# An exponential placed ahead of the gelu on ScalarE

### What does this kernel compute?

```python
sim = jnp.einsum('bhwie,bhwje->bhwij', bq, bk2) * QK_SCALE
sim = jnp.where(mask, -jnp.finfo(sim.dtype).max, sim)
attn = jax.nn.softmax(sim, -1)
out = jnp.einsum('bhwij,bhwje->bhwie', attn, bv2)
...
hg = xn @ W1 + b1
a, gate = jnp.split(hg, 2, -1)
return a * jax.nn.gelu(gate, approximate=False) @ W2 + b2
```

### Which lines change?

The exponential of a unit is issued one step earlier in the loop (`E_LAG` 8 in place of `P_LAG` 9), at the end of the step. It comes behind the step's last copies and ahead of the gelu; where a step has no gelu and the next no split of weights at its head, the order of ScalarE's instructions stays as it was. At the head of step 2 of the first body of a layer the split of the value weights now stands behind the exponential.

```diff
-V_LAG, M_LAG, T_LAG, P_LAG, A_LAG, O_LAG, WO_LAG = 2, 6, 7, 9, 10, 10, 12
+V_LAG, M_LAG, T_LAG, E_LAG, P_LAG, A_LAG, O_LAG, WO_LAG = 2, 6, 7, 8, 9, 10, 10, 12
...
                         high_weights(layer, 1, (2,))
-                    if live(unit(g, n, P_LAG), NUNITS):
-                        u, s = unit(g, n, P_LAG), slot(n, P_LAG, 2)
-                        act.wait_ge(subbed, u + 1)
-                        nc.scalar.activation(dsub[:, s, :], dsub[:, s, :], ACT.Exp, scale=8.0).then_inc(expd, 1)
                     if layer is not None and b == 0 and n == 0:
...
                     gate_copy(g, b, layer, n, 1)
+                    if live(unit(g, n, E_LAG), NUNITS):
+                        u, s = unit(g, n, E_LAG), slot(n, E_LAG, 2)
+                        act.wait_ge(subbed, u + 1)
+                        nc.scalar.activation(dsub[:, s, :], dsub[:, s, :], ACT.Exp, scale=8.0).then_inc(expd, 1)
                     if n == 1 and live(g - 3, BODIES):
                         act.wait_ge(gate_copied, (g - 2) * NFC)
                         nc.scalar.activation(gate[:, :, :].rearrange("p a b -> p (a b)"), gate[:, :, :].rearrange("p a b -> p (a b)"), ACT.Gelu).then_inc(gelu_done, 1)
```

### What does the profiler show before the change?

How to read it: one execution, slowest core, us unless ns; L and a number is a source line. 1 busy time by engine, 2 the same in 40 slices (tenths; PEclk the granted TensorE clock), 3 DMA queues, 4 the chain that set the end, 5 groups by cost and what they waited for, 6 DMA issues and landing times.

```text
span 3511.2 us, 158490 instructions
## 1 busy us (share of the span) xinstructions
PE 3240.8 (92%) x64656; PEld 2541.7 (72%) x64656; DVE 2815.1 (80%) x6588; ACT 2640.8 (75%) x4953; POOL 2879.3 (82%) x2552
## 2 busy tenths in 40 slices
PE   3899998999998999999999999999999999999968
PEld 2677777777777777777777777777777777777735
DVE  7778888878878877888887788888788887887746
ACT  4677877777787778777877878787787777778635
POOL 4999888888988888898888889888888888898500
PEclk9999999999999999999999999999999999999989
DMA  3122322222322222232222232222222222222201
GB/s 88 50 64 68 85 71 63 69 65 63 86 76 54 77 64 63 74 81 60 73 68 65 70 80 73 55 77 65 67 78 69 61 69 64 68 70 63 73 16 39
DMA packets 169997, 235.39 MB, mean 67 GB/s; under 512 B 44486, under 2 KB 65476, under 8 KB 169284
## 3 DMA queue, kind: packets, MB, share of 16 engines
q1 hardware_dynamic: 169284, 225.30, 24.4%
HBM read 21.75 MB, written 2.10 MB: 7 GB/s over the span
## 4 chain that ended last, share of the span: by engine, by line
PE 53%; DVE 19%; issue 14%; ACT 11%; POOL 2%; ACTq 0%; DVEq 0%; DMA 0%; POOLq 0%
PE ps L464 12%; PE ps L471 11%; PE ps L588 8%; PE ps L512 7%; PE ps L551 4%; PE ps L490 4%; PE ps L524 4%; DVE t L925 3%; DVE smax L1110 3%; ACT qk L705 3%; DVE roots L951 2%; DVE dsub L1114 2%; DVE gate L1016 2%; ACT L731 2%; DVE bst L880 1%
## 5 line engine op out<-in xcount | busy, mean ns | idle before, releaser
L1198 POOL TENSOR_TENSOR qk<-qk,rot 128x512 f32<-128x512 f32 x768 | 990.1, 1289 | 120.0 <-DVE t L925 116.4
L1201 POOL TENSOR_TENSOR qk<-qk,t 128x512 f32<-128x512 f32 x768 | 986.1, 1284 | 69.4 <-DVE t L925 9.5
L925 DVE TENSOR_TENSOR t<-ps,rot 128x512 f32<-128x512 f32 x768 | 527.7, 687 | 393.2 <-ACT qk L705 382.8
L1211 POOL TENSOR_TENSOR qk<-qk,roots 128x512 f32<-128x512 f32 x768 | 792.0, 1053 | 6.7 <-DVE roots L997 6.7
L766 ACT ACTIVATE pT<-ps 128x512 f32<-128x512 f32 x384 | 229.9, 599 | 536.7 <-PE ps L471 536.7
L464 PE MATMUL ps<-wqkv_hi,xh 128*128 128x512 f32 x1152 | 568.0, 493 | 58.3 <-ACT qT L740 44.3
L934 DVE TENSOR_REDUCE roots<-sq 128x8 f32<-128x512 f32 x768 | 521.8, 679 | 0.0
L708 ACT ACTIVATE sq<-qk 128x512 f32<-128x512 f32 x768 | 485.1, 632 | 24.4
L705 ACT ACTIVATE qk<-ps 128x512 f32<-128x512 f32 x768 | 456.7, 595 | 61.4 <-PE ps L464 61.3
L471 PE MATMUL ps<-ident,qk 128*128 128x128 f32 x3072 | 462.2, 273 | 15.3 <-POOL qk L1211 12.5
L471 PEld LDWEIGHTS ps<-ident,qk 128*128 128x128 f32 x3072 | 379.7, 141 | 129.8 <-POOL qk L1211 16.8
(11 more groups left out here) (117 smaller groups left out, 6028.3 us busy)
## 6 DMA issues: line engine op xcount, KB each, us to landing
vw<-v_sb SPq DMA_DIRECT2D x1152, 128.0 KB
vw<-v_sb SPq DMA_DIRECT2D x768, 64.0 KB, 2.1
wqkv_raw<-L_ffn_Wqkv SPq DMA_DIRECT2D x36, 256.0 KB, 3.4
qk<-L_attn_X SPq DMA_DIRECT2D x16, 256.0 KB, 2.9
wo_sb<-L_ffn_Wo SPq DMA_DIRECT2D x6, 512.0 KB, 4.0
out<-t SPq DMA_DIRECT2D x8, 256.0 KB, 2.3
w_raw<-L_ffn_W SPq DMA_DIRECT2D x6, 341.0 KB, 3.3
w_sb<-L_ffn_W SPq DMA_DIRECT2D x12, 57.0 KB
```

The source lines that it names most:

```text
L925: nc.vector.tensor_tensor(t2[:, s, kind, :].rearrange("p (h a d) -> p h a d", a=2, d=DH // 2), x, sin, ALU.mult).then_inc(rotated, 1)
L1198: nc.gpsimd.tensor_tensor(x, x, cos, ALU.mult).then_inc(cos_done, 1)
L1201: nc.gpsimd.tensor_tensor(y, y, t2[:, s, kind, :], ALU.add).then_inc(summed, 1)
L1211: nc.gpsimd.tensor_tensor(x, x, r, ALU.mult).then_inc(normed, 1)
```

### How long did it take before?

| | |
|---|---|
| time, median of 3 runs | 3510.87 us |
| profiled execution: time, span | 3513.07 us, 3511.2 us |
| TensorE matmul busy | 3240.8 us (92%) |
| GpSimd busy | 2879.3 us (82%) |
| VectorE busy | 2815.1 us (80%) |
| ScalarE busy | 2640.8 us (75%) |
| chain that ended last | PE 53%, DVE 19%, issue 14%, ACT 11%, POOL 2% |
| mean granted TensorE clock | 0.983 |

### Did it help?

About level: a run takes 0.45% less time than it did.

The changed kernel takes 3495.36 us, the median of 4 runs (3493.99 to 3499.34), beside 3511.97 us for the kernel before on the same chip. The ratio is 0.9955 with a 95% interval of 0.994 to 0.9969: faster by 16.6 us, about 0.35 us in each of the 47 bodies that load a table for the gelu. The profiled execution's span is 3494.5 us at a mean granted clock of 0.984 (0.983 before).

The account below looks back on a forecast made before the run. The prediction took TensorE to bound the kernel on average, but ScalarE where the change acts, with VectorE setting the pace afterwards. 46 bodies times 0.65 us is 30 us, so 3511 less 30 gives 3481 us, range 3450 to 3506.

Parts of the forecast that it names:

- ScalarE sets the pace at the gelu, and what follows comes 1.28 us earlier.: Behind the gelu: with the exponential's table load moved one step later, copies of qk and qT should come 1.28 us earlier.
- The table load, now at the end of step 2, keeps the next copy of qk where it was.: At that step's end: the load blocks ScalarE, so neither the qk copy nor VectorE's chain to o_sb comes earlier.
- From there 0.65 us of 1.28 remain, since the product with the gate no longer waits for TensorE.: Behind o_sb: VectorE's product with the gate, after 0.66 us of waiting before, follows at once; about 0.65 us remain.
- VectorE sets the pace from there, so 0.65 us carry into each body.: From the product with the gate on: VectorE sets the pace, so 46 times 0.65 us gives 30 us.
- The strongest way to the other side: Load amid copies delays next step's qk copy and queries: some 0.3 us lost per body, 3525 us; slower by over 0.2%: 0.05.
- the forecast of 30 us: Whole kernel: 46 bodies each keep 0.65 us of the moved table load's 1.28 us, 3511 less 30 is 3481 us.
- That all of 1.28 us could hold, 59 us: Whole kernel: the case in which each body keeps the full 1.28 us of the moved load, 59 us in all.

### Why the prediction held, and two of its terms did not

**The main cause.** The exponential ahead of the gelu lets ScalarE load the exponential's table one step later, behind the copies of qk and qT for which VectorE and TensorE stood waiting. With that load put back right behind the gelu, and the exponential left ahead of it, the kernel took 3514.75 us, no faster than before. Most of the gain was then lost on VectorE: a 128 x 4 addition of the layer-norm statistics (line 886) came to start inside a GpSimd instruction, and took 1064 ns in the median where it had taken 165. With that addition in a form that does not wait for GpSimd, a reduction of one input, the changed kernel took 3455.19 us, 56.8 us less than the kernel before beside it; as it stands it is 16.6 us faster.

The forecast was 3481 us with a range of 3450 to 3506, and the time was 3495.36. Point by point:

- *ScalarE sets the pace at the gelu, and what follows comes 1.28 us earlier.* Right. VectorE and TensorE both started 1.42 us earlier, and ScalarE's share of the chain that ended last went from 11% to 3%. Of the 0.14 us on top of the load, 0.12 are an overlap that the new order brings: the exponential started at 1729.08 us, 0.12 us ahead of the end of the gate copy, where before the gelu's table load had begun only behind it (1737.34 us, the copy ending at 1737.32).
- *The table load, now at the end of step 2, keeps the next copy of qk where it was.* Right: 10.93 us after the last gate copy before, 10.96 after. The same held for o_sb, 0.08 us earlier.
- *From there 0.65 us of 1.28 remain, since the product with the gate no longer waits for TensorE.* The mechanism was right and the size too small. That product came 0.83 us earlier, and the instructions behind it gained more, so that 1.08 us remained at the layer-norm statistics.
- *VectorE sets the pace from there, so 0.65 us carry into each body.* This is the step that failed. VectorE does set the pace, but its chain did not keep its length. The addition of line 886 had been starting just between two GpSimd instructions. VectorE came 1.08 us earlier and GpSimd's next instruction 1.42 us, and so the addition began 0.26 us behind that instruction's start and waited for its end. 1.08 us became 0.21 in the body shown above and 0.20 in the median of 45 bodies. Three bodies at the beginning of a layer gained about 1.6 us each. All 45 make up 13.6 us of the 16.6; where the other 3 us arose was not traced.
- *The strongest way to the other side, the load in the middle of the copies costing the next step more than the head start covers.* It did not happen, as the second point shows.

So the forecast of 30 us missed a loss of 40 and had a gain that was too small; the two partly cancelled, and that the time fell inside the range was in part luck. That all of 1.28 us could hold, 59 us, was named as the case without a loss. With the wait taken away the kernel gained 56.8, but not in that way: 1.10 us in the median body, and 2.5 to 2.6 us in each of the three at the beginning of a layer.

The wait could have been suspected beforehand. The trace of the kernel before had a line of the same kind: line 1043, an operation on two small tensors from SBUF, the core's on-chip memory (count, duration ns min/median/max, first and last start):

```profile
L1043 DVE SCALAR_TENSOR_TENSOR lnm<-mv,roots x48: 153/1219/1272, 203.2 to 3369.0; 128x4 f32<-128x4 f32 x48
```

It took 1219 ns in the median and 153 at least, and the 45 long ones all started inside an instruction of GpSimd. The Trainium skill, page "SBUF — State Buffer", section "Who interferes with whom", says that a VectorE instruction with two SBUF inputs contends with a GpSimd instruction that reads SBUF, and that the one issued second is blocked until the other has finished. By that page the small addition waits or not by its start alone, and the traces agree: line 886 took 0.16 us where it started ahead of a GpSimd instruction, and 1.05 us where it started inside one.

### What carries over to other kernels?

When a move on one engine shifts another in time, look at the second engine's short instructions, and at the spread between their shortest and median duration: a wait for another engine can stand inside the duration, as busy time, as it did here, and can come and go with the start. A table load is worth placing by who waits right behind it; here 1.28 us were taken from ahead of two waiting engines and put where only the next copy was held. Where a change gains less than its mechanism says, compare the busy time of engines that it does not touch: 31.8 us more on VectorE, with the same instructions, led to the cause.

### What did the runs show of the hardware?

- In the changed kernel an addition of an immediate, reading one 128 x 4 tensor from SBUF, waited for GpSimd as the addition of two tensors did (1081 ns in the median, beside 1064); a reduction of one input did not (164 ns, 167 at most). The same section of the Trainium skill says that such an addition can take both of VectorE's ports to SBUF and then contends, and that a reduction never does on this chip; both forms agree with it here.
- Not every instruction with an immediate waited. In the kernel before, line 973, a shift of integers with an output in groups of three columns, took 211 to 231 ns in 98 instructions, though 81 of them started inside an instruction of GpSimd. Line 997, a multiplication of floats with an input in such groups, took 225 to 234 ns in 98, of which 84 started inside one, so it is not the integers. Which property keeps these two from waiting was not tried.
- Each of the 46 loads of the exponential's table took 1283 ns. In the kernel with the load put back right behind the gelu, the gaps ahead of and behind both loads are 0.01 to 0.02 us: the gelu's load ran from 1595.50 us for 1.28 us, the gelu from 1596.80 for 1.49, the next load from 1598.30 for 1.28, and the instruction behind it began at 1599.60. The Trainium skill, page "ScalarE: Activation LUTs", section "What ACT_TABLE_LOAD costs", gives the same load and adds about 1380 ns of draining for each switch; these rows show no such time around it, and the measurement decides.
